# A graph layer on one Trainium2 core: half of the last row group of the adjacency matrix turned by eight transposing DMAs instead of by TensorE

### What is the reference?

```python
# first layer: quantised product with the weight, then with adj
x = _act_quant(input, act_alpha, bit)
weight_q = _weight_quant((weight - mean) / std, wgt_alpha, wb)
support = relu(matmul(x / act_delta, weight_q / wgt_delta) * act_delta * wgt_delta)
support_q = _act_quant(support, act_alpha2, bit)
output = matmul(adj / adj_scaling_factor, support_q / support_delta) * adj_scaling_factor * support_delta
x1 = layernorm(x + output)

# second layer: product with the normalised, symmetrised adj
S = (adj + adj.T) * 0.5 + eye
deg = sum(S, axis=1)
dinv = where(deg > 0, deg ** -0.5, 0.0)
y = adj @ (dinv[:, None] * S * dinv[None, :])
return layernorm(x1 + y @ x1)
```

### Which lines change?

In the last row group (S = 3) column blocks 8 to 15, which are columns 1024 to 2047 of adj, are no longer turned by TensorE. ScalarE scales and splits each slab's right half as it lies (`right_high`, with the row sum; it takes the place of the separate row sum), VectorE writes the remainder over the slab itself (`right_low`), and SyncE's queue issues two transposing DMAs per slab, one for the high half and one for the low half, from SBUF to SBUF (`transpose_right`), 256 KB each. The high halves pass through the space of `sa`, so the first two pair loads come after the transposing DMAs; the loads of z wait for them as well. The column sums of these blocks are taken by VectorE from the turned halves (`last_columns`), ahead of the degree terms and of `moments(11)`, while `moments(10)` is moved ahead of them. The remaining eight turns of the group take new places among the matmuls.

```diff
--- before.py
+++ after.py
@@ -31,6 +31,7 @@
     J = 4
     NS = NB // J
     H = NB // 2
+    DT = (3,)
     LOADS = [(0, 1), (1, 1), (2, 2), (4, 4), (8, 4), (12, 4)]
     NZD = NB - J
     NP = NS * H
@@ -102,6 +103,9 @@
         ts = lnb[:, 2:4, :]
         ust = lnb[:, :, :].rearrange("p j f -> p (j f)").bitcast(F16).rearrange(
             "p (k t f) -> p k t f", k=J, t=2)
+
+        sa_h = sa[:, :, :, :].rearrange("p n k f -> p (n k f)").bitcast(F16).rearrange("p (s c) -> p s c", s=J)
+        nat_l = nat[:, :, :].rearrange("p j n -> p (j n)").bitcast(F16).rearrange("p (j h t c) -> p j h t c", j=J, h=2, t=2)
 
         xr = at_hi[:, :, N // 2:N].bitcast(F32)
         t1 = at_lo[:, 2:4, N // 2:N].bitcast(F32)
...
@@ -194,6 +204,22 @@
 
             return zst[:, k % 2, :, :] if k < NZD else z[:, k, :, :]
 
+        def turns(S):
+
+            return NB // 2 if S in DT else NB
+
+        def turned(S):
+
+            return sum(turns(s) for s in range(S))
+
+        def summed(S, j, h):
+
+            return sum(J if s in DT else 2 * J for s in range(S)) + h * J + j
+
+        def split(S, j):
+
+            return J * DT.index(S) + j
+
         def spread_bank(S):
             return TB + 2 if S == 0 else TB + 3
 
@@ -221,8 +247,11 @@
             def load_nat(S, j, h):
 
                 if S > 0:
-                    sp.wait_ge(tb_ready, (S - 1) * NB + 8 * h + 8)
-                    sp.wait_ge(rs_done, (S - 1) * 2 * J + h * J + j + 1)
+                    if h == 1 and S - 1 in DT:
+                        sp.wait_ge(tr_lo[S - 1, j], 16)
+                    else:
+                        sp.wait_ge(tb_ready, turned(S - 1) + 8 * h + 8)
+                        sp.wait_ge(rs_done, summed(S - 1, j, h) + 1)
                 sp.dma_start(nat[:, j, h * (N // 2):(h + 1) * (N // 2)], adj_half[S * J + j, h]).then_inc(ld_nat[j][h], 16)
 
             def load_x(m):
@@ -233,8 +262,10 @@
                 sp.dma_start(xe[:, m % 2, :], x_blk[m]).then_inc(ld_xe[m % 2], 16)
 
             def load_z(k):
-                sp.wait_ge(tb_ready, NS * NB)
-                sp.wait_ge(rs_done, NS * 2 * J)
+                sp.wait_ge(tb_ready, turned(NS))
+                sp.wait_ge(rs_done, summed(NS, 0, 0))
+                for j in range(J):
+                    sp.wait_ge(tr_lo[NS - 1, j], 16)
                 sp.wait_ge(st_z[k % 2], 16 * (k // 2) + 16)
                 sp.dma_start(z[:, k, :, :], z_d[k]).then_inc(ld_z[k], 16)
 
@@ -243,7 +274,9 @@
                 if n >= 2:
                     sp.wait_ge(b_done, 2 * (n - 1))
                 else:
-                    sp.wait_ge(s1_ready, NB)
+                    for j in range(2 * n, 2 * n + 2):
+                        sp.wait_ge(tr_hi[NS - 1, j], 16)
+                    sp.wait_ge(nl_done, J * len(DT))
                 G, p = n // H, n % H
                 sp.dma_start(sa[:, n % 2, :, :], adj_pair[p, :, :, G * F:(G + 1) * F]).then_inc(ld_sa[n % 2], 16)
 
@@ -262,6 +295,15 @@
                 for j in range(J):
                     load_nat(S, j, h)
 
+            def transpose_right(S, *js):
+
+                for j in js:
+                    k, c = slice(H, NB), slice((J * S + j) * P, (J * S + j + 1) * P)
+                    sp.wait_ge(nh_done, split(S, j) + 1)
+                    sp.dma_start_transpose(at_hi[:, k, c], sa_h[:, j, :]).then_inc(tr_hi[S, j], 16)
+                    sp.wait_ge(nl_done, split(S, j) + 1)
+                    sp.dma_start_transpose(at_lo[:, k, c], nat_l[:, j, 1, 0, :]).then_inc(tr_lo[S, j], 16)
+
             load_half(1, 0)
             load_x(0)
             load_x(1)
@@ -271,16 +313,19 @@
             load_x(3)
             load_half(2, 1)
             load_x(4)
-            load_pair(0)
-            load_pair(1)
             load_x(5)
             load_x(6)
             load_half(3, 0)
             load_x(7)
             load_half(3, 1)
             load_x(8)
-            for m in range(9, NZD + 1):
+            transpose_right(3, 0, 1)
+            load_x(9)
+            transpose_right(3, 2, 3)
+            for m in range(10, NZD + 1):
                 load_x(m)
+            load_pair(0)
+            load_pair(1)
             for k in range(H - 2):
                 load_z(k)
             load_x(NZD + 1)
@@ -413,7 +458,7 @@
 
             def sum_rows(S, j, h):
 
-                n = S * 2 * J + h * J + j
+                n = summed(S, j, h)
                 act.wait_ge(ld_nat[j][h], 16 * S + 16)
                 if n > 0:
                     act.wait_ge(rs_done, n)
@@ -424,9 +469,20 @@
                 for k in ks:
                     if k == 0:
                         act.wait_ge(sc_done, S + 1)
-                    act.wait_ge(tb_ready, S * NB + k + 1)
+                    act.wait_ge(tb_ready, turned(S) + k + 1)
                     nc.scalar.activation(at_hi[:, k, S * F:(S + 1) * F], ps[:, TB + k % 4, :], ACT.Copy,
                                          scale=s_a[:, S:S + 1], accum_out=colsum[:, k, S:S + 1]).then_inc(ah_done, 1)
+
+            def right_high(S, *js):
+
+                for j in js:
+                    act.wait_ge(sc_done, S + 1)
+                    act.wait_ge(ld_nat[j][1], 16 * S + 16)
+                    if split(S, j) >= J:
+                        act.wait_ge(tr_hi[DT[DT.index(S) - 1], j], 16)
+                        act.wait_ge(nl_done, split(S, j) - J + 1)
+                    nc.scalar.activation(sa_h[:, j, :], nat[:, j, N // 2:N], ACT.Copy, scale=s_a[:, S:S + 1],
+                                         accum_out=rowsum[:, S * J + j, 1:2]).then_inc(nh_done, 1)
 
             def normalise(m):
 
@@ -445,7 +501,8 @@
                 normalise(m)
                 i = m % 2
                 if m >= NZD:
-                    act.wait_ge(tb_ready, NS * NB)
+                    for j in range(J):
+                        act.wait_ge(tr_lo[NS - 1, j], 16)
                 elif m >= 2:
                     act.wait_ge(st_z[i], 16 * (m // 2))
                 nc.scalar.activation(z_home(m)[:, 0, :], ts[:, i, :], ACT.Identity, scale=rv[:, i, 1:2],
@@ -533,18 +590,17 @@
 
             for j in range(J):
                 sum_rows(3, j, 0)
-            sum_rows(3, 0, 1)
-            sum_rows(3, 1, 1)
             x1_out(6)
-            sum_rows(3, 2, 1)
-            sum_rows(3, 3, 1)
-            at_high(3, 0, 1, 2, 3, 4, 5, 6)
+            at_high(3, 0, 1)
+            right_high(3, 0, 1)
+            at_high(3, 2, 3)
+            right_high(3, 2)
+            at_high(3, 4, 5)
             x1_out(7)
-            at_high(3, 7, 8, 9, 10)
+            at_high(3, 6, 7)
+            right_high(3, 3)
             x1_out(8)
-            at_high(3, 11, 12, 13, 14)
             x1_out(9)
-            at_high(3, 15)
             x1_out(10)
 
             x1_out(11)
@@ -673,10 +729,29 @@
 
             def at_low(S, *ks):
                 for k in ks:
-                    dve.wait_ge(ah_done, S * NB + k + 1)
+                    dve.wait_ge(ah_done, turned(S) + k + 1)
                     nc.vector.scalar_tensor_tensor(out=at_lo[:, k, S * F:(S + 1) * F], in0=ps[:, TB + k % 4, :],
                                                    scalar=s_a[:, S:S + 1], in1=at_hi[:, k, S * F:(S + 1) * F],
                                                    op0=ALU.mult, op1=ALU.subtract).then_inc(at_done, 1)
+
+            def right_low(S, *js):
+
+                for j in js:
+                    dve.wait_ge(nh_done, split(S, j) + 1)
+                    nc.vector.scalar_tensor_tensor(out=nat_l[:, j, 1, 0, :], in0=nat[:, j, N // 2:N], scalar=s_a[:, S:S + 1],
+                                                   in1=sa_h[:, j, :], op0=ALU.mult, op1=ALU.subtract).then_inc(nl_done, 1)
+
+            def last_columns(*ks):
+
+                for k in ks:
+                    if k == H:
+                        for j in range(J):
+                            dve.wait_ge(tr_hi[NS - 1, j], 16)
+                            dve.wait_ge(tr_lo[NS - 1, j], 16)
+                    else:
+                        dve.wait_ge(cs_done, k - H)
+                    nc.vector.tensor_tensor_reduce(bb[:, 1, 0, 0, :], at_hi[:, k, (NS - 1) * F:], at_lo[:, k, (NS - 1) * F:],
+                                                   1.0, 0.0, ALU.add, ALU.add, colsum[:, k, NS - 1:NS]).then_inc(cs_done, 1)
 
             def moments(m):
 
@@ -812,10 +887,12 @@
             largest(3)
             scales(3)
             at_low(3, 0, 1)
+            right_low(3, 0, 1)
             moments(7)
             at_low(3, 2)
             nc.vector.tensor_reduce(bsc[:, 0:1], pow2[:, :], AX.X, ALU.max).then_inc(dg_step, 1)
             at_low(3, 3)
+            right_low(3, 2)
             dve.wait_ge(dg_step, 1)
             nc.vector.tensor_scalar(bsc[:, 0:1], bsc[:, 0:1], 4.0, 2.0, ALU.mult, ALU.add).then_inc(dg_step, 1)
             at_low(3, 4)
@@ -826,20 +903,24 @@
             moments(8)
             dve.wait_ge(dg_step, 3)
```

(44 more changed lines are left out.)

### What does the profiler show before the change?

How to read it: one execution, slowest core, us unless ns; L and a number is a source line. 1 busy time by engine, 2 the same in 40 slices (tenths; PEclk the granted TensorE clock), 3 DMA queues, 4 the chain that set the end, 5 groups by cost and what they waited for, 6 DMA issues and landing times.

```text
span 528.5 us, 6722 instructions
## 1 busy us (share of the span) xinstructions
PE 519.6 (98%) x2618; PEld 273.0 (52%) x2618; DVE 313.5 (59%) x469; ACT 195.1 (37%) x361; POOL 96.9 (18%) x185
## 2 busy tenths in 40 slices
PE   8999999999999999999999999999999999999996
PEld 7688656455564444444444444444444444444444
DVE  5897788987798555889879979831031211111122
ACT  3688767888773233233233233311011010010000
POOL 2554000544256463000000000000011100010001
PEclk9999999999999999999999999999999999999999
DMA  8900545958436633323323233303022111112111
GB/s 291 404 22 1 182 176 164 307 189 292 184 120 232 211 134 120 103 100 117 116 84 120 87 113 98 102 0 120 0 81 79 41 64 57 40 41 79 41 40 40
DMA packets 27240, 63.34 MB, mean 120 GB/s; under 512 B 2633, under 2 KB 2889, under 8 KB 27081
## 3 DMA queue, kind: packets, MB, share of 16 engines
q1 hardware_dynamic: 24816, 55.45, 30.9%
q0 software_dynamic: 2240, 7.34, 3.6%
q10 hardware_dynamic: 152, 0.13, 0.1%
HBM read 50.33 MB, written 11.53 MB: 117 GB/s over the span
## 4 chain that ended last, share of the span: by engine, by line
PE 60%; DVE 0%; POOLq 0%; DVEq 0%; issue 0%; POOL 0%
PE ps L1084 31%; PE ps L1061 28%; DVE bb L729 0%; POOLq L49 0%; DVE x1t L891 0%; DVE lnb L881 0%; DVEq L49 0%; DVE bst L884 0%; DVE mv L886 0%; POOL rv L387 0%
## 5 line engine op out<-in xcount | busy, mean ns | idle before, releaser
L1061 PE MATMUL ps<-nat,bb 128*128 128x512 f16 x768 | 166.1, 379 | 0.1
L1061 PEld LDWEIGHTS ps<-nat,bb 128*128 128x128 f16 x768 | 75.0, 98 | 91.0 <-DVE bb L729 0.6
L697 DVE SCALAR_TENSOR_TENSOR lnb<-ps,c,lnb 128x512 f32<-128x512 f32 x31 | 23.2, 747 | 130.5 <-PE ps L1084 130.3
L991 PE MATMUL ps<-q_u,at_hi 128*128 128x512 f16 x256 | 97.0, 379 | 0.0
L991 PE MATMUL ps<-q_u,at_lo 128*128 128x512 f16 x256 | 97.0, 379 | 0.0
L440 ACT ACTIVATE x1t<-lnb,rv 128x512 f32<-128x512 f32 x31 | 25.2, 811 | 173.3 <-POOL rv L360 173.3
L472 ACT ACTIVATE bb<-sa,dk 128x512 f16<-128x512 f32 x64 | 43.9, 716 | 101.9 <-DVE sa L713 57.0
L1084 PE MATMUL ps<-nat,at_hi 128*128 128x512 f16 (+2 forms) x272 | 76.7, 366 | 0.0
L1084 PE MATMUL ps<-q_u,at_hi 128*128 128x512 f16 (+2 forms) x272 | 76.7, 366 | 0.0
L729 DVE SCALAR_TENSOR_TENSOR bb<-sa,dk,bb 128x512 f16<-128x512 f32 x64 | 47.1, 763 | 31.5 <-ACT bb L472 31.2
L353 POOL TENSOR_TENSOR rv<-mv,cst 128x1 f32<-128x1 f32 x15 | 2.9, 190 | 291.1 <-DVE mv L702 291.1
(11 more groups left out here) (105 smaller groups left out, 480.7 us busy)
## 6 DMA issues: line engine op xcount, KB each, us to landing
nat<-in_adj_dram SPq DMA_DIRECT2D x32, 512.0 KB, 7.6
sa<-in_adj_dram SPq DMA_DIRECT2D x32, 512.0 KB, 3.6
lnb<-in_x_dram SPq DMA_DIRECT2D x16, 256.0 KB, 3.2
x_scratch<-x1t POOLq DMA_DIRECT2D x16, 256.0 KB, 2.8
lnb<-x_scratch SPq DMA_DIRECT2D x16, 256.0 KB, 2.7
out_dram<-x1t SPq DMA_DIRECT2D x15, 256.0 KB, 2.0
at_hi<-in_x_dram SPq DMA_DIRECT2D x3, 1024.0 KB, 12.8
z_scratch<-bb POOLq DMA_DIRECT2D x12, 256.0 KB, 3.7
```

Of the source, the lines that this page charges most:

```text
L697: nc.vector.scalar_tensor_tensor(out=ts[:, i, :], in0=src, scalar=scale, in1=xe[:, i, :], op0=ALU.mult, op1=ALU.add).then_inc(freed, 1)
L991: mm = nc.tensor.matmul(ps[:, m % J, :], a[:, k, m * P:(m + 1) * P], q_sb[:, k, :], start=(k == 0 and a is at_hi), stop=(k == NB - 1 and a ...
L1061: mm = nc.tensor.matmul(ps[:, u_bank(i), :], bb[:, n % 2, a, kk, j * P:(j + 1) * P], z[:, k, t, :], start=(k == 0 and a + t == 0), stop=(k ...
```

### How fast was the old version?

| | before |
|---|---|
| median of three runs | 530.55 us (530.18 to 531.08) |
| profiled execution, own time | 530.59 us |
| its span | 528.5 us |
| granted TensorE clock, mean | 0.998 |
| TensorE matmul busy | 519.6 us, 98% of the span |
| VectorE busy | 313.5 us, 59% |
| ScalarE busy | 195.1 us, 37% |
| GpSimd busy | 96.9 us, 18% |
| DMA, mean over the span | 120 GB/s, 63.34 MB |

### What was expected?

TensorE, busy almost without a gap, was taken as the bound, with a second chain level with it. Eight turns less gave 527.0 us, but the last transpose at 162.5 us against break-even 159.5 us lost 3 us: 533.5 us, range 528.3 to 544.

### Did it help?

Run time went up by 1.6%.

The change made the kernel slower: 539.37 us median of four runs (537.1 to 540.97), against 530.38 us of four runs before (530.18 to 531.08). The ratio is 1.0164, with a 95% interval of 1.0120 to 1.0208.

The account below looks back on a forecast made before the run.

Parts of the forecast that it names:

- Eight turns are worth 3.5 us of TensorE's row: TensorE's row of work: one turn costs 0.44 us, removing eight saves 3.5 us, so TensorE would be done at 527.0 us.
- A second chain runs level with TensorE, so its delay, not the turns, sets the end: Chain feeding pairs of B: almost no slack, VectorE's fourth-pair low half begun at 206.06 us, TensorE's products at 207.32 us.
- The last transpose lands near 162.5 us, in the middle between full overlap and one after the other: Transposing DMAs: last lands at 158.3 us if overlapped, about 167 us if serial; 162.5 us taken, hence 3 us lost.
- The point up to which nothing would be lost: Chain before block 11's moments: the last transpose must land near 159.5 us for the kernel to break even.
- Column sums start when the last transpose has landed: VectorE ahead of block 11's moments: the eight column sums stand behind the last transposing DMA, taken near 162.5 us.
- Eight column sums, four degree terms and two small steps cost 7.3 us: VectorE ahead of block 11's moments: sums 0.75 us each, 6 us; degree terms and small steps about 1.3 us.
- GpSimd gives back 3 us, since block 10 is out of its way: GpSimd before block 11: no block 10 left in the way, which gives back some 3 us.
- The time moves by the chain's delay: 3 us: End of kernel: last transpose at 162.5 us against break-even near 159.5 us, hence 3 us lost, 533.5 us.

### Why was the prediction right in its direction and short in its size?

The main cause: the change takes 3.8 us off TensorE, but puts the serial chain that makes the pairs of B (VectorE's layernorm statistics of block 11, GpSimd, the store of the block, ScalarE's and VectorE's halves of B) 9.4 us later, and that chain was level with TensorE before. Its first low half begins at 188.56 us instead of 179.19. TensorE then waits 11.6 us for pairs of B where it waited for none, and the kernel takes 539.37 us instead of 530.38. With the column sums alone left out the kernel took 534.5 us; with the transposing DMAs left out as well 532.3 us; with GpSimd's part of five blocks cut short in addition 531.6 us; and with the first two pair loads also back in their old place 529.6 us, the first low half then at 179.10 us. From the changed kernel to that last one the chain came 9.5 us earlier and the time fell by 9.8 us.

The forecast was 533.5 us, 3 us slower than before; 9.0 us slower was measured.

**Eight turns are worth 3.5 us of TensorE's row.** Right. TensorE was ready for B at 187.7 instead of 191.53 us.

**A second chain runs level with TensorE, so its delay, not the turns, sets the end.** Right. In the kernel before, TensorE stood idle for 0.1 us in all 768 products with B, so its own row of work set the time, but its fourth pair was ready with no slack to speak of (low half begun at 206.06 us, product at 207.32). In the run that brought the chain back to its old time, with the eight turns still gone, TensorE still waited 2.7 us: that is where most of the gain went, and the ratio to before was 0.9990 (0.9978 to 1.0001). Without a shorter chain the eight turns are worth about half a microsecond (at most 1.2 us by the interval), and that with part of GpSimd's work left out. What they would be worth with a chain that is shorter than before, no run shows: cutting GpSimd's work in the kernel before left it at 530.3 us, but moved the first low half by only 0.17 us.

**The last transpose lands near 162.5 us, in the middle between full overlap and one after the other.** Near: 161.3 us (157.38 plus 3.9). The middle was taken because nothing priced a transposing DMA, so this is partly luck. Transposes do overlap: an issue held the queue 1.2 to 2.6 us and a landing took 3.3 to 5.3 us. The point up to which nothing would be lost was given as 159.5 us; its own terms (164.20 + 3 - 7.3) give 159.9 us, a slip of 0.4 us that changes nothing here.

**Column sums start when the last transpose has landed.** Wrong. They started at 166.26 us, 5 us later. The load of x block 10 stood behind all eight transposing DMAs in SyncE's queue; it landed at 163.89 us, `moments(10)` waited 5.39 us for it, and VectorE works in order. Put ahead of the last slab's two transposes, that load gave back only 2.3 us of the chain, as it delayed them. Issued from ScalarE's queue, with no column sums, it no longer kept `moments(10)` waiting. The forecast had priced the transposes as data to wait for, and put at nothing what stands behind them in the queue. The issues took 12.0 us of it, but that is the smaller part: with plain DMAs of the same size in their place, each issued in 0.6 to 0.9 us, the load still went out at 157.70 us instead of 159.04, and from ScalarE's queue it went out at 154.13 us. An in-order queue makes a load wait for the data of whatever is in front of it, here the split of the last slab, which VectorE finished at 156.9 us in the changed kernel.

**Eight column sums, four degree terms and two small steps cost 7.3 us.** Nearly right: from 166.26 to 174.38 us is 8.1 us, with one sum of 1.5 us among those of 0.7.

**GpSimd gives back 3 us, since block 10 is out of its way.** Wrong in the net. The wait did go: GpSimd took block 11 up 0.1 us after its statistics were done, against 3.4 us before. But from the moments of block 11 to the first low half took 12.5 us (176.07 to 188.56) against 13.3 before: 0.8 us came back. GpSimd's three tiny operations for block 11 took 4.3 us (176.17 to 180.42) where before they took 1.75 us (169.30 to 171.05). They now ran beside VectorE's adds for the first pairs. The first four rows are after the change, the last three before it:

```profile
175.99 1.25 DVE L784 SCALAR_TENSOR_TENSOR sa<-at_hi,inv_a,sa 128x1024 f32<-128x1024 f16 x1
176.17 1.12 POOL L400 TENSOR_SCALAR rv<-mv 128x1 f32<-128x1 f32 x1 [4.89 <-DVE mv L777]
177.28 1.28 DVE L788 SCALAR_TENSOR_TENSOR sa<-at_lo,inv_a,sa 128x1024 f32<-128x1024 f16 x1
177.38 1.61 POOL L403 TENSOR_TENSOR rv<-rv,nhalf 128x1 f32<-128x1 f32 x1
...
169.30 0.27 POOL L355 TENSOR_SCALAR rv<-mv 128x1 f32<-128x1 f32 x1
169.66 0.56 POOL L358 TENSOR_TENSOR rv<-rv,nhalf 128x1 f32<-128x1 f32 x1
170.32 0.73 POOL L360 TENSOR_SCALAR rv<-mv,rv 128x1 f32<-128x1 f32 x1
```

After the change, the first GpSimd operation ends within 0.05 us of the end of VectorE's, and the same operation takes 0.19 us where VectorE runs none of these. That the adds are the reason is read from the times. With the transposing DMAs and the column sums left out, GpSimd came to block 11 only when VectorE had done with these adds, and the same three operations took 1.3 us (172.52 to 173.80). The Trainium skill, GPSIMD Engine Reference, section 1 (Specifications), says that GpSimd's SBUF interfaces are shared with VectorE and lists VectorE instructions with two SBUF inputs as a source of contention. These adds read both inputs from SBUF, and the trace agrees in these rows. Not every such pair collides: before the change the operation at 169.66 us took 0.56 us beside an add that had begun at 169.64 us.

**The time moves by the chain's delay: 3 us.** The rule was right and the sum too small. The late start of the column sums added 5.0 us, GpSimd 2.2 and the sums 0.8, and the last transpose took 1.2 off, which puts the chain 9.4 us back and not 2.6 (or 3, with the slip above). The range, 528.3 to 544 us, held the result, but partly by luck: its upper part stood for a transposing DMA that costs several times a plain one and makes TensorE wait in the last group, and neither happened. Landing took 3.3 to 5.3 us against 2.7 for the plain transfers that it was reckoned from, and TensorE stood nowhere in that group. Slack of 1.5 us that the third pair had before, since it was ready at 199.09 + 1.26 = 200.35 us for a product at 201.9 (1.26 us from low half to product, as from 208.59 to 209.85 us after the change), was used up first: TensorE began the third pair 7.95 us later than before.

**Not in the forecast: the clock.** From the third pair's first product to the end of the span took 328.85 us, against 326.6 before (528.5 - 201.9). TensorE had stood still for 9.95 us, and its granted clock was then 0.50, the lower of its two levels (1.2 GHz), from 206 to 214 us:

```profile
206.00:214.00 8.00, 4.15 (x10) 1.49 (x11) 3.40 (x5) 3.35 (x5) 3.02 (x7) 0.50 0.34 112
```

That is 2.25 us, a quarter of the loss. The waits, minus the turns, plus the clock give 11.6 - 3.8 + 2.25 = 10.1 us, and the spans of the two profiled executions differ by 10.2 us (their medians by 9.0). That the wait brought the clock down is read from the rows: in each other kernel above with one wait of 3.5 to 9.4 us the granted clock was low behind it, too, and no run tests it by itself.

**What a first theory missed in testing.** Column sums and late loads behind the transposes were taken for the whole of the delay. With both gone, by leaving out the sums and the DMAs, the kernel still took 532.3 us and not 527.0. GpSimd's in-order work on the blocks held the chain then: it took up block 8 2.3 us later than before, behind VectorE's splits of whole slabs, and block 10 took it 2.1 us longer. With GpSimd's part cut short, the store of z block 11 held it, which took 5.1 us because 1 MB of pair loads, moved by the change into the same stretch as ten z loads, kept the DMA engines busy; with those loads back in their place it took 2.7 us. In the changed kernel itself that store took 2.64 us, so this holder was hidden behind the others. How the loss divides between these holders can't be read off one by one, as each fix uncovered the next.

### What carries over to other kernels?

When the busiest engine has no idle time, look for the chain that feeds it with zero slack before taking work off it; here the fourth pair's low half ended just as TensorE wanted it, and with the chain at its old time 3.5 us of removed work bought about half a microsecond. Count a DMA that replaces engine work three times: as time to landing, as time in its issuing queue for whatever stands behind it (its issue, and its wait for its own data), and as the new work (here the column sums that had come free with the PSUM eviction) that it puts on the chain. A cause taken away shows the next one, so measure the chain's own milestone, not only the end.

### What did the runs show of the hardware?

- A transposing DMA of 128 x 1024 float16 from SBUF to SBUF held SyncE's queue for 1.2 to 2.6 us and landed 3.3 to 5.3 us after issue in the changed kernel; a plain one between the same places, 0.6 to 0.9 us and, in the median, 3.8 to 4.0 us. By the profile, the DMA engines' busy share was 1.15 at 186 GB/s from 150 to 155 us while transposes ran, and the packets under 512 B rose from 2,633 to 11,080.
- GpSimd's 128 x 1 operations for block 11 took 1.1 to 1.6 us beside VectorE's 128 x 1024 adds in the changed kernel. The same three took 0.19, 0.56 and 0.27 us for block 8 without them, and one in the kernel before took 0.56 us beside an add that had begun 0.02 us ahead of it.
- After a stand of 9.95 us TensorE's granted clock was 0.50 for the next products. With the x loads issued from ScalarE's queue and no column sums, TensorE waited 3.13 and 1.61 us, and the clock stayed at 1.00 in the stretch from 196 to 212 us. After single waits of 3.46 and 3.89 us, in the kernels without transposing DMAs and column sums, it was 0.89 in that stretch.
